# Graph network kernel: changes to the stage that sorts the edges and prepares their records

## The edit

- Each partition's edges are counted per block instead of below each boundary. Blocks are taken in pairs: `pair` is the id divided by 256, `unit` is 1 for an edge in the even block of a pair and 1024 for one in the odd. One instruction for each pair and list multiplies the comparison by `unit` and sums it, so a sum holds two counts of at most 800. There are 13 pairs, so 26 full-width instructions. Six small ones unpack the sums and form `cum` again. Ten full-width ones ahead of them prepare `pair` and `unit`, where two casts stood before.
- The products of the attribute rounds are widened: each of the four takes `we_blk` four times over, 128 columns instead of 32, and writes 128 columns of its own. ACT reads the first 32 of each.
- `attr` is loaded in two DMAs, of 112 and of 13 partitions, instead of one of 125.
- The zero rows are written by SP: 50 direct DMAs, each of one whole tile for all 128 partitions, whose address comes from a register. They stand between the last `attr` load and the store of `rec`. DVE works out their addresses in one instruction instead of ten.
- POOL makes the comparisons of the places (`hits`), three ahead at most; DVE waits for `hit_rdy`, POOL for `ranked`.
- POOL zeroes three quarters of `recs` at the start and the rest where it zeroed all of it.
- PE waits for the counts after five steps of the attribute rounds instead of fifteen. Three steps then stand between the two small groups of products, and two more ahead of the last.

The core of the diff ("..." marks lines left out):

```diff
         unused = [arena[:, N_OH + i * EC:N_OH + (i + 1) * EC] for i in range(4)]
...
             for i in range(ATT_BUFS):
-                sp.dma_start(attr[0:EP, i, :, :], attr_d[:, i * ATT:(i + 1) * ATT, :]).then_inc(attr_in[i], 16)
+                for rows in (slice(0, EP16), slice(EP16, EP)):
+                    sp.dma_start(attr[rows, i, :, :], attr_d[rows, i * ATT:(i + 1) * ATT, :]).then_inc(attr_in[i], 16)
...
+            sp.wait_ge(row_zero, 1)
+            sp.wait_ge(gap_set, 1)
+            for g in range(0, 2 * NB, 10):
+                _, ends = nc.values_load_multi_w_load_instructions(
+                    gap_i[0:1, 0, g:g + 10], engines=[ENG.SP], min_val=0, max_val=TM - 1,
...
+                for j in range(10):
+                    sp.dma_start(msgs.rearrange("(p t) w -> p t w", t=TM)[:, bass.ds(ends[j], 1), :].rearrange("p o w -> p (o w)"),
+                                 bn[:, 0:2, :].rearrange("p a f -> p (a f)")[:, 0:MSG]).then_inc(gap_out, 16)
...
+            nc.gpsimd.memset(recs[:, H_RECS:EC, POS_ + 1:REC], 0.0)
...
-            nc.gpsimd.memset(recs[:, :, POS_ + 1:REC], 0.0).then_inc(work_zero, 1)
...
-            for b in range(2 * NB):
-                nc.gpsimd.indirect_dma_start(
...
+            nc.gpsimd.memset(recs[:, 0:H_RECS, POS_ + 1:REC], 0.0).then_inc(work_zero, 1)
+
+            pool.wait_ge(counts_set, 2)
+            for b in range(NB):
+                if b >= len(hits):
+                    pool.wait_ge(ranked, b - len(hits) + 1)
+                nc.gpsimd.tensor_scalar(hits[b % len(hits)], key, float(b), None, ALU.is_equal).then_inc(hit_rdy, 1)
...
-                    k = QUAD * HEADS
-                    ins = nc.tensor.matmul(psG[0:EP, i % 2, 0, k * j:k * (j + 1)], onehot_t[:, i % 2, j, 0:EP],
-                                           we_blk[:], start=True, stop=True)
+                    ins = nc.tensor.matmul(psG[0:EP, i % 2, j, :].rearrange("p (o k) -> p o k", o=QUAD),
+                                           onehot_t[:, i % 2, j, 0:EP], rep(we_blk[:], QUAD), start=True, stop=True)
...
-            for b in range(NBX + 1):
-                V.tensor_scalar(unused[b % 2], key, thr[:, b:b + 1], 0.0, ALU.is_lt, ALU.add,
-                                accum_out=cum[:, 0, b:b + 1])
...
+            for b in range(PAIRS):
+                for i in range(2):
+                    V.scalar_tensor_tensor(unused[2 * (b % 2) + i], pair[i], float(b), unit[i], ALU.is_equal, ALU.mult,
+                                           accum_out=packed[:, PAIRS * i + b:PAIRS * i + b + 1])
...
+            V.tensor_scalar(packed_i[:, 1, :], packed_i[:, 0, :], DIGIT - 1, None, ALU.bitwise_and)
+            V.tensor_scalar(packed_i[:, 2, :], packed_i[:, 0, :], DIGIT.bit_length() - 1, None, ALU.arith_shift_right)
...
+                ins = V.tensor_tensor_scan(cum[:, i, 1:NBX + 1], in_block[:, i, :], zeros[:, 0:NBX], 0.0, ALU.add, ALU.add)
...
+            V.tensor_scalar(gap_i[:, 0, :].rearrange("p (a b) -> p a b", b=NB), ends[:, 2:4, :], 1.0 / P, -1.0,
+                            ALU.mult, ALU.add).then_inc(gap_set, 1)
...
             for b in range(NB):
-                V.tensor_tensor_scan(ranks[b % 2], hits[b % 3], zeros, base[:, b:b + 1], ALU.add, ALU.add)
-                if b + 1 < NB:
-                    V.tensor_scalar(hits[(b + 1) % 3], key, iota[:, b + 1:b + 2], None, ALU.is_equal)
-                drain()
-                V.copy_predicated(place, hits[b % 3].bitcast(I32), ranks[b % 2])
+                dve.wait_ge(hit_rdy, b + 1)
+                V.tensor_tensor_scan(ranks[b % 2], hits[b % len(hits)], zeros, base[:, b:b + 1], ALU.add, ALU.add)
+                drain()
+                V.copy_predicated(place, hits[b % len(hits)].bitcast(I32), ranks[b % 2]).then_inc(ranked, 1)
```

More of the change, by code:

```diff
@@ L32 @@
 NBX = NB + 1
+PAIRS = NBX // 2
+DIGIT = 1024
 NLAST = N - (NB - 1) * P
@@ L294, in gnn @@
         ranks = [psA[:, 4 * i:4 * i + 4, :].rearrange("p a b -> p (a b)")[:, 0:EC] for i in range(2)]
-        unused = [hits[0], hits[1], flat_acc[:, 0:EC], flat_acc[:, 3 * T:3 * T + EC]]
+        unused = [arena[:, N_OH + i * EC:N_OH + (i + 1) * EC] for i in range(4)]
+        pair_i = [x.bitcast(I32) for x in unused]
+        pair = key, cnt
+        unit = hit, flat_acc[:, 0:EC]
+        packed = flat_acc[:, 4 * T:4 * T + 2 * PAIRS]
+        packed_i = flat_acc[:, 4 * T + 2 * PAIRS:4 * T + 8 * PAIRS].bitcast(I32).rearrange("p (a b) -> p a b", a=3)
+        in_block = flat_acc[:, 4 * T + 8 * PAIRS:4 * T + 8 * PAIRS + 2 * NBX].rearrange("p (a b) -> p a b", a=2)
         base_ps = psA[:, 2:4, :].rearrange("p a (b c) -> p (a b) c", c=P)
@@ L563, in _ @@
                     sp.wait_ge(attr_t, g * ATT_BUFS + (i + 1))
-                    sp.dma_start(attr[0:EP, i, :, :],
-                                 attr_d[:, bass.ds(g * (ATT_BUFS * ATT) + (i + ATT_BUFS) * ATT, ATT), :])\
-                        .then_inc(attr_in[i], 16)
+                    for rows in (slice(0, EP16), slice(EP16, EP)):
+                        sp.dma_start(attr[rows, i, :, :],
+                                     attr_d[rows, bass.ds(g * (ATT_BUFS * ATT) + (i + ATT_BUFS) * ATT, ATT), :])\
+                            .then_inc(attr_in[i], 16)
+            sp.wait_ge(row_zero, 1)
[3 more added lines that the diff above has]
+                    gap_i[0:1, 0, g:g + 10], engines=[ENG.SP], min_val=0, max_val=TM - 1,
+                    skip_runtime_bounds_check_because="the map of a region ends within it")
+                for j in range(10):
+                    sp.dma_start(msgs.rearrange("(p t) w -> p t w", t=TM)[:, bass.ds(ends[j], 1), :].rearrange("p o w -> p (o w)"),
+                                 bn[:, 0:2, :].rearrange("p a f -> p (a f)")[:, 0:MSG]).then_inc(gap_out, 16)
             sp.wait_ge(recs_set, 1)
@@ L1206, in _ @@
             nc.tensor.matmul(base_ps[:, 1, 0:2], ones[:], vio[:, 2:4], start=True, stop=True).then_inc(base_mm, 1)
+            attr_rounds(pe, 0, 1, attr_transposes, bias_products, range(5, 8))
             pe.wait_ge(map_col, 1)
@@ L1210, in _ @@
                 .then_inc(map_mm, 1)
+            attr_rounds(pe, 0, 1, attr_transposes, bias_products, range(8, ATT_STEPS))
             pe.wait_ge(map_col, 2)
@@ L1217, in _ @@
                              diag[:, 2:6, :].rearrange("p a b -> p (a b)"), start=True, stop=True).then_inc(base_mm, 1)
[L1218 removed]
+            attr_rounds(pe, 1, 2, attr_transposes, bias_products)
             attr_rounds(pe, 2, ATT_ROUNDS, attr_transposes, bias_products)
@@ L1572, in _ @@
             V.memset(vio[:], 0.0)
+            V.memset(cum[:, :, 0:1], 0.0)
             V.memset(dst_local[:, T:T + BODY], -1.0)
@@ L1607, in _ @@
             drain()
-            V.tensor_tensor(totc[:, 0:NB], cum[:, 1, 1:NB + 1], cum[:, 1, 0:NB], ALU.subtract)
+            V.tensor_copy(packed_i[:, 0, :], packed)
+            drain()
+            V.tensor_scalar(packed_i[:, 1, :], packed_i[:, 0, :], DIGIT - 1, None, ALU.bitwise_and)
+            V.tensor_scalar(packed_i[:, 2, :], packed_i[:, 0, :], DIGIT.bit_length() - 1, None, ALU.arith_shift_right)
+            drain()
+            V.tensor_copy(in_block.rearrange("p a (b d) -> p d (a b)", d=2), packed_i[:, 1:3, :])
+            drain()
+            for i in range(2):
+                ins = V.tensor_tensor_scan(cum[:, i, 1:NBX + 1], in_block[:, i, :], zeros[:, 0:NBX], 0.0, ALU.add, ALU.add)
+            ins.then_inc(counts_set, 1)
+            V.tensor_copy(totc[:, 0:NB], in_block[:, 1, 0:NB])
             drain()
```

49 lines of the change are left out of this document (18 added, 31 removed).

## The computation

```python
x, src, dst, edge_attr_32, edge_type_8, edge_weight = ...   # (3125,128) (100000,) (100000,) (100000,32) (100000,) (100000,)
h = relu(layernorm(x)); xw = h @ weight
x = x + h + relu(batchnorm(segment_sum(edge_weight[:, None] * xw[dst], src) + bias))        # layer 0
h = relu(layernorm(x)); x = x + segment_sum((h @ weight_rel)[src, edge_type], dst)           # layer 1
h = relu(layernorm(x)); x = x + attention_2(h, src, dst)                                     # layer 2
h = relu(layernorm(x)); x = x + attention_3(h, src, dst, edge_attr @ We + be)                # layer 3
```

## Where the time went without the edit

| | us |
|---|---|
| median of 3 runs | 4634.09 |
| lowest and highest of them | 4626.75, 4639.99 |
| profiled execution | 4627.09 |
| its span | 4625.4 |
| preparing stage, to the first message DMA | 254.83 |

### Profiler output for the unedited kernel

How to read it: one execution, slowest core, us unless ns; L and a number is a source line. 1 busy time by engine, 2 the same in 40 slices (tenths; PEclk the granted TensorE clock), 3 DMA queues, 4 the chain that set the end, 5 groups by cost and what they waited for, 6 DMA issues and landing times. The chain is left out here.

```text
span 4625.4 us, 62956 instructions
## 1 busy us (share of the span) xinstructions
PE 2950.9 (64%) x16123; PEld 2546.0 (55%) x16123; DVE 2127.7 (46%) x5357; ACT 1501.9 (32%) x3920; POOL 3204.5 (69%) x3287
## 2 busy tenths in 40 slices
PE   6765555545745444343436888888985777777777
PEld 5664455435743333333335767777774655666665
DVE  8853333324543001000004555555556777777777
ACT  3231111100004433333334444444443344444442
POOL 1667777777823777777776777777772777777773
PEclk7587767767877555555556666666667788888888
DMA  3563333337733111111113344444432555555553
GB/s 100 189 173 121 134 134 123 133 116 267 283 125 138 54 53 51 54 54 54 54 54 108 109 109 107 109 108 108 109 106 83 157 157 158 157 156 159 157 155 91
DMA packets 263281, 562.93 MB, mean 122 GB/s; under 512 B 70741, under 2 KB 84579, under 8 KB 262006
## 3 DMA queue, kind: packets, MB, share of 16 engines
q0 software_dynamic: 119152, 279.48, 21.8%
q1 hardware_dynamic: 133708, 266.25, 17.0%
q10 hardware_dynamic: 10090, 13.23, 1.0%
HBM read 410.29 MB, written 149.98 MB: 121 GB/s over the span
## 5 line engine op out<-in xcount | busy, mean ns | idle before, releaser
L762 POOL DMA_INDIRECT work<-rel_table,idx_b x793 | 757.5, 955 | 376.7 <-issue 372.2
L746 POOL DMA_INDIRECT msgs<-work,idx_a x806 | 813.5, 1009 | 281.5 <-issue 242.7
L776 POOL DMA_INDIRECT work<-kv_table,idx_a x806 | 769.1, 954 | 282.7 <-issue 242.2
L776 POOL DMA_INDIRECT work<-gat_table,idx_a x806 | 769.7, 955 | 263.6 <-issue 263.0
L1349 PE MATMUL banks<-work,arena 128*128 128x128 f32 x1616 | 384.8, 418 | 597.5 <-DMA work<-rel_table,idx_b 449.1
L1349 PEld LDWEIGHTS banks<-work,arena 128*128 128x128 f32 x1616 | 337.5, 312 | 650.7 <-issue 650.7
L852 ACT ACTIVATE arena<-iota,dst_local 128x128 f32<-128x128 f32 x1616 | 513.8, 389 | 512.4 <-PE banks L1098 512.2
L1111 PE MATMUL banks<-work,arena 128*128 128x136 f32 x3232 | 650.4, 363 | 39.3 <-DVE work L1509 28.7
L1111 PEld LDWEIGHTS banks<-work,arena 128*128 128x128 f32 x3232 | 585.7, 262 | 108.0 <-issue 90.8
L977 ACT ACTIVATE arena<-iota,dst_local 128x128 f32<-128x128 f32 x808 | 257.1, 389 | 541.4 <-PE banks L1349 541.4
L1098 PE MATMUL banks<-nil 128*128 128x272 bf16 x1616 | 419.6, 352 | 0.0
(11 more groups left out here) (327 smaller groups left out, 4669.1 us busy)
## 6 DMA issues: line engine op xcount, KB each, us to landing
work<-msgs SPq DMA_DIRECT2D x105, 516.0 KB, 5.8
attr<-turned_all SPq DMA_DIRECT2D x204, 256.0 KB
turned_all<-work SPq DMA_DIRECT2D x202, 256.0 KB, 3.6
w_rel<-turned_all SPq DMA_DIRECT2D x200, 256.0 KB, 2.7
work<-rel_table SPq DMA_DIRECT2D x1664, 0.5 KB
msgs<-work,idx_a POOLq DMA_INDIRECT x806, 2.4
work<-gat_table,idx_a POOLq DMA_INDIRECT x806, 2.5
work<-kv_table,idx_a POOLq DMA_INDIRECT x806, 2.9
```

Source lines behind the costliest of these rows:

```text
L746: nc.gpsimd.indirect_dma_start(msgs_all, bass.IndirectOffsetOnAxis(ap=idx_a[:, t:t + 1], axis=0), msg_ring[:, t % SPAN, :], None).then_inc ...
L762: nc.gpsimd.indirect_dma_start(row_ring[:, t % SPAN, :], None, rel_table, bass.IndirectOffsetOnAxis(ap=idx_b[:, t:t + 1], axis=0)).then_in ...
L776: nc.gpsimd.indirect_dma_start(ring[:, t % SPAN, :], None, table, bass.IndirectOffsetOnAxis(ap=idx_a[:, t:t + 1], axis=0)).then_inc(quad_i ...
```

## Measured

New time over old: 0.9948, so faster.

| us | before | the change |
|---|---|---|
| median of 5 runs each | 4632.41 | 4608.58 |
| lowest and highest | 4626.75, 4639.99 | 4605.93, 4611.47 |
| span of the profiled execution | 4625.4 | 4606.8 |
| store of `rec` issued | 187.15 | 156.29 |
| first message DMA | 254.83 | 227.03 |

The ratio of the times is 0.9948, with a 95% interval of 0.9934 to 0.9963: faster by 0.5%, 23.8 us by the medians. Forecast were 4604 us and 30.2 us.

A forecast was written before the change was run, and what follows sets the result against it. POOL's chain was taken to bound the kernel, started by the store of `rec`: 187.1 - 156.9 = 30.2 us earlier, so 4627.1 becomes 4597, plus 7.0 to the median: 4604 us. The range runs from 4593 to 4625.

The forecast's parts named there:

- What bounds the kernel: POOL's chain from the first message DMA (254.83 us), traced back to the store of `rec`, issued at 187.1 us.
- Counts: DVE's counts before the bases: 26 replace 54, taking 26.3 us at the old pace, ready at about 64.5.
- Bases: Between counts and places loop: 14.4 us becomes 11.7 plus half of PE's 5; loop starts at 78.5, not 101.2.
- Places: DVE's loop without the comparison: 2.90 us a turn, 72.5 for 25, records done at 152.0; POOL keeps up.
- the first rival: Places loop: the running sum shuts POOL's comparisons out; time 4610 or 4626 us by their cost; chance 0.12.
- Attribute steps: PE beside the places loop: 2.4 GHz, 1.33 us a step; step 45 ends at 125.5, step 50 near 133.
- Split loads: `attr` loads in 112 and 13 partitions: taken as hidden, about 0.75 us a step against 2.3 unsplit.
- Zero rows on SP: Between last `attr` load and store: 50 DMAs at 0.49 plus 5 register loads at 1.23, 30.7 us; store at 156.9.
- Everything behind 187.1 keeps its length: Behind the store of `rec`: nothing changes length, so the store's 30.2 us gain reaches the total time.
- not spread any better: `attr` loads: if splitting didn't spread them, they would hold a step at 2.3 us, the store at about 190.
- The clock stays low: Rival, PE's attribute steps: 2.56 us each, SP's zero rows end at 201, 14 us late, 4648 us; chance 0.09.
- SP's queue swallows the gain: Rival, SP's zero rows: at 1.0 us each they take 56, store at 182, 4629 us, no change; chance 0.12.

The follow-up runs named there:

- the spread: The change, with SP's 50 zero rows issued between the `attr` loads of turns 2 to 8 instead of behind them: 4594.30 us, ratio 0.9937.
- POOL silent: The change, with the comparisons of the places back on DVE and none on POOL: 4608.12 us, ratio 0.9960.
- PE's half alone: The kernel before, with only the wide products and the split `attr` loads: 4624.31 us, ratio 0.9996.

## Review

### Why the prediction was right, point by point

- **What bounds the kernel.** Right: POOL's chain, the first message DMA, the store of `rec` (first message DMA forecast at 225, measured 227.0). Moving the store moved the time. Against the change, the store and the time by the ratios came 41 and 43 us later with narrow products, 21.5 and 23 with loads of 125 partitions, 5 and 5.5 with DVE's comparisons, and 5 and 5 earlier with the spread; against the kernel before, 18.6 and 21 later with SP's zero rows alone.
- **Counts.** Forecast ready at 64.5, measured 62.7: the new form needs 0.95 us each (3.81 for four), not 1.01.
- **Bases.** Forecast start of the loop 78.5 (76 to 81), measured 75.4: 12.7 us behind the counts instead of 14.0, with 0.30 and 1.25 us of waits for PE. The five steps put in between cost less than taken.
- **Places.** Right: 2.90 forecast, 2.91 measured, records done at 149.1 against 152.0 only for the earlier start. The price of a comparison on POOL, though, was put at 0.7 us, with 1.85 as its far end; in the loop it takes 2.83 by the median. By the first rival's own sum (1.88 plus the comparison) a turn should then have been over 4 us. It was not: the comparisons run beside sum and copy, and stretch to 2.83 while they do. The rival falls by its mechanism, not by its price. Its reading of the zero-row DMAs was sound: in the last turn before the change, in which no comparison follows the sum, one that starts inside the sum lasts 1.84 us too.

```profile
182.73 0.97 POOL L697 DMA_INDIRECT msgs<-bn,gap_i  x1 [0.30 <-issue]
184.01 1.84 POOL L697 DMA_INDIRECT msgs<-bn,gap_i  x1 [0.30 <-issue]
```

  Why the sum holds such a DMA and not a comparison stays open. And the margin is gone: POOL's comparisons follow each other every 2.91 us (102.69 to 105.60), all of DVE's turn. The Trainium skill, "SBUF — State Buffer", section "Who interferes with whom", says that of such a pair the later one waits for all of the other. The loop doesn't show that for DVE: its sum and copy keep the lengths that they have with POOL silent.
- **Attribute steps.** Right, and shown by taking each half away: the low clock behind PE's idle 6.86 us until about 69, then 1.00; steps of 1.305 us; last load at 120.2, forecast 126.2. The difference is the earlier counts and bases and the quicker return of the clock.
- **Split loads.** Right in kind: unsplit, a step is held, at 2.09 us where 2.3 was forecast, and the store comes at 178, not 190.
- **Zero rows on SP.** From the last load to the store 30.7 us were forecast, and 36.1 measured (120.2 to 156.3). The five register loads take 7.3 together instead of 6.15, since two of them last 2.1 each; the DMAs start 0.52 apart by the median instead of 0.49, and some of the gaps are longer, up to 1.6. The term was too small by 5.4 us, the last load too late by 6.0; so the store at 156.3 against 156.9 is right by luck: the two errors cancel.
- **"Everything behind 187.1 keeps its length"** is the step that failed, and it explains why 23.8 us came out instead of 30. The profiled executions differ by 18.6 us: 30.9 won at the store; 3.1 lost up to the first message DMA, where the tails' wait grew from 36.06 to 40.12; 7.8 lost in the message series; 1.4 lost in all that follows, of which 4.6 between the last message DMA and the first DMA of the next series (140.8 against 136.2), while the later stretches together gave 3.2 back. Of these only the series is systematic. From the store to the first message DMA it takes 66.3 to 70.7 us in the nine kernels whose tails stand behind the gathers, and the stretch of 140.8 takes 133.5 to 138.1 in the thirteen other kernels; the change's profiled execution lies at the long end of both. The message series takes 1058.1, 1056.1 and 1062.4 us (mean 1058.9) in the three kernels in which POOL issues the 50 zero rows, and 1059.8 to 1069.3 (mean 1065.0) in the eleven in which it doesn't. That is one execution of each kernel, and the two ranges overlap a little, but the medians of the single DMA don't: 958 against 969 or 970 ns in every one. From the store to the end of the span it is the same 6 us: 4436.9 by the mean in the three, 4442.8 in the six others whose tails stand behind the gathers. So about 6 of the 30 us went there, which also fits the kernel with loads of 125 partitions, as slow as before with its store 9.4 us earlier. The rest is within what these executions scatter: the runs of one kernel lie up to 19 us apart, and the profiled one of before lay 5.3 us under its median.
- **Its cause** is narrowed down, not found. The move of the zero rows off POOL brings it about by itself. The two new semaphores don't, nor do the wide products, and ten such DMAs don't undo it. Whether it is their number or where POOL's later instructions or its descriptors lie wasn't tried.
- **The rivals.** "The clock stays low" and "not spread any better" are real mechanisms that the change avoids; each run that brought one about lost all of the gain in time, or more. Both runs had SP's zero rows ahead of the store; DVE's records were done at 177.3 and 156.1 in them, against 187.1 before, so without those rows there each would have kept a part of the gain. "SP's queue swallows the gain" holds in small: SP was the last comer and cost 7 us at the store, and the spread got 5 of them back.

### What to carry to other kernels

When two engines' chains end together, look at both: here PE's half alone was worth nothing. DVE's half alone wasn't run; by the estimate above it is worth some 10 of the 31 us, and then PE's steps hold the store. Work moved to an idle queue should stand where that queue waits for others, not at its end ahead of the one DMA that everybody needs. And a large transfer moved out of a crowded stretch takes room in another: look at the DMA share there for as long as the transfer lasts, not only where it starts.

### What the runs showed of the hardware

- A comparison of 128x800 numbers takes POOL 2.20 us at the shortest, 2.83 by the median beside DVE's loop and 4.16 at the longest, beside DVE's copies of the whole width; DVE needs 0.61. POOL's memset writes 8800 numbers in 7.44 us, so its pace for writing says nothing of its pace for reading and comparing.
- Beside a comparison on POOL some tiny instructions of DVE stretch, while most keep their 0.13 to 0.21 us. Two lines that do, in the change and with POOL silent, and POOL's comparisons beside them:

```profile
68.71 0.75 DVE L1675 TENSOR_SCALAR rounded<-rounded 26x4 int32<-26x4 int32 x1
...
70.14 0.67 DVE L1682 TENSOR_SCALAR n_tiles<-rounded_f 26x2 f32<-26x2 f32 x1
```

```profile
68.28 0.16 DVE L1670 TENSOR_SCALAR rounded<-rounded 26x4 int32<-26x4 int32 x1
...
69.11 0.15 DVE L1677 TENSOR_SCALAR n_tiles<-rounded_f 26x2 f32<-26x2 f32 x1
```

```profile
64.46 6.34 POOL L722 TENSOR_SCALAR scores<-scores 128x800 f32<-128x800 f32 x2 [14.29 <-DVE scores L1656]
70.77 2.20 POOL L722 TENSOR_SCALAR acc<-scores 128x800 f32<-128x800 f32 x1
```

  The Trainium skill, "SBUF — State Buffer", section "Who interferes with whom", says that this operation can run in a mode that takes the port pair shared with GpSimd, and that of two such instructions the second to issue is then blocked until the first has finished. The later line agrees: it ends at 70.81, and POOL's second comparison at 70.80. The earlier one doesn't: it ends at 69.46, 1.3 us before that comparison.
- 11 or 12 ns more for each of 806 DMAs, from an edit some 70 us ahead of them, cost about 6 us, as much as moving the comparisons to POOL gained at the store. In a kernel that one queue bounds, the median of that queue's instruction belongs among the first numbers to compare.
